# Perceiver block: queries begin with four tiles, VectorE adds in the last head, first latents roped early, absolute sums in half pieces

### What does this kernel compute?

```python
# x: (32, 32, 512), ctx: (32, 257, 128); 16 heads, K = 128, D_CQ = 384, R = 64
q_hk  = (layernorm(x) @ Wq.T).reshape(B, S, 16, 128)     # "project"
q_big = einsum('bshk,hkq->bshq', q_hk, w_kc_q)           # "compress"
q_big = rope(q_big)                                      # "products" and "add"
kv_r  = rope(ctx)                                        # "prepare"
q_r   = einsum('bshq,hqr->bhsr', q_big, W_qr)            # "reduce"
k_r   = einsum('bld,hdr->bhlr', kv_r, W_kr)              # folded: q_r @ W_kr.T is "absorb"
attn  = softmax(einsum('bhsr,bhlr->bhsl', q_r, k_r))
ctx_c = einsum('bhsl,bld->bhsd', attn, kv_r)
...
def weight_quant(w):                                     # four feed-forward weights
    scale = 1.0 / clip(mean(abs(w)), EPS)                # "absolutes": sums of |w|
    return clip(round(w * scale), -1, 1) / scale
```

### Which lines change?

Four things move. The layer norm begins with tiles 0 to 3, uses three banks, and projects the first half before tiles 4 to 7 are normed; wq and wc of head 0 are loaded earlier. In head 15 VectorE adds chunks 0 and 1, and reduce(14) and absorb(14) come behind both halves of compress(15). The buffers of the latents are set up beside the query stage (three slots instead of four), loaded after head 1's loads, and block 0 and the end rows are roped by GpSimd before head 14's additions; in the attention stage wv and wo are now loaded ahead of block 3. Each piece is loaded and summed as two halves of 1,024 columns, in one buffer of half the size: one before copy_q(h, 1), one behind exchange(h, 1).

```diff
@@ sync
                     for h in range(H):
                         if h:
                             sp.wait_ge(wq_low_done, h)
-                        sp.dma_start(wq_raw[:, :], dram["wq0"][h].rearrange("p c k -> p (c k)")).then_inc(wq_in, 16)
-                        if h:
+                            load_wq(h)
                             sp.wait_ge(wc_low_done, h)
-                        sp.dma_start(wc_raw[:, :], dram["wkcq"][h]).then_inc(wc_in, 16)
+                            load_wc(h)
...
-                        if h:
-                            sp.wait_ge(abs_done, h)
-                        sp.dma_start(piece[:, :], dram["ffw"][h]).then_inc(piece_in, 16)
+                        for k in range(2):
+                            if h or k:
+                                sp.wait_ge(abs_done, 2 * h + k)
+                            half_piece = slice(k * PIECE // 2, (k + 1) * PIECE // 2)
+                            sp.dma_start(piece[:, :], dram["ffw"][h][:, half_piece]).then_inc(piece_in, 16)
+                        if h == 1:
+                            load_latents(sp)
@@ tensor
-                    ln_tensor(pe, 0, LN_BANKS, tiles=EARLY, split=0)
-                    project(0)
-                    for h in range(H):
+                    ln_tensor(pe, 0, LN_BANKS, tiles=range(NT // 2), split=0)
+                    project(0, (0,))
+                    ln_tensor(pe, 0, LN_BANKS, tiles=range(NT // 2, NT // 2 + 2), split=0)
+                    compress(0, 0)
+                    ln_tensor(pe, 0, LN_BANKS, tiles=range(NT // 2 + 2, NT), split=0)
+                    project(0, (1,))
+                    compress(0, 1)
+                    project(1)
+                    for h in range(1, H - 1):
                         compress(h, 0)
-                        if h:
-                            reduce(h - 1)
+                        reduce(h - 1)
                         compress(h, 1)
-                        if h:
-                            absorb(h - 1)
-                        if h + 1 < H:
-                            project(h + 1)
+                        absorb(h - 1)
+                        project(h + 1)
+                    compress(H - 1, 0)
+                    compress(H - 1, 1)
+                    reduce(H - 2)
+                    absorb(H - 2)
+                    pe.wait_ge(last_added, 4)
                     reduce(H - 1)
                     absorb(H - 1)
@@ scalar
                     for h in range(H):
-                        absolutes(h)
+                        if h:
+                            absolutes(2 * h)
                         copy_q(h, 1)
+                        if h == 0:
+                            absolutes(0)
                         if h + 1 < H:
                             split_wq(h + 1)
                         exchange(h, 0)
                         if h:
                             copy_qr(h - 1)
                         exchange(h, 1)
+                        absolutes(2 * h + 1)
                         if h:
                             copy_qa(h - 1)
@@ vector
+                    def add_last(j):
+                        dve.wait_ge(rope_prod, 2 * H - 1 + j)
+                        dve.wait_ge(outer_used, 2 * H - 1 + j)
+                        for m in range(2):
+                            kept = roped[:, (H - 1) % 2, m, half(j)]
+                            dve.tensor_tensor(kept, kept, turned[:, m, half(j)], ALU.add).then_inc(last_added, 1)
...
-                        products(h, 0)
-                        products(h, 1)
+                        for j in range(2):
+                            products(h, j)
+                            if h == H - 1:
+                                add_last(j)
@@ gpsimd
                     for h in range(H):
+                        if h == H - 2:
+                            rope_latents(pool)
+                            rope_ends(pool)
...
-                            pool.wait_ge(rope_prod, n)
-                            add(0)
-                            pool.wait_ge(outer_used, n)
-                            add(1)
+                            if h < H - 1:
+                                pool.wait_ge(rope_prod, n)
+                                add(0)
+                                pool.wait_ge(outer_used, n)
+                                add(1)
@@ attention stage
-            SLOTS, KEPT, LCH = 4, 7, 2
+        SLOTS, KEPT, LCH = 3, 7, 2
...
-                    load(0)
-                    sp.dma_start(rope[:, :, :, :], dram["rope_kv"]).then_inc(rope_in, 16)
-                    sp.dma_start(end_kv[:, 0, :], dram["ctx"][:, LAST, :]).then_inc(end_in, 16)
-                    sp.dma_start(rope_end[:, :, :], dram["rope_end"]).then_inc(end_in, 16)
-                    for b in range(1, SLOTS):
-                        load(b)
                     sp.dma_start(wv[:, :, :], dram["wkckv"].rearrange("h k d -> k h d")).then_inc(w_in, 16)
                     sp.dma_start(wo[:, :, :], dram["wo0"].rearrange("h k n -> k h n")).then_inc(w_in, 16)
                     for b in range(SLOTS, B):
-                        load(b)
+                        load(sp, b)
...
-                    pool.wait_ge(rope_in, 16)
-                    prepare(0)
-                    ends()
-                    prepare(1)
+                    prepare(pool, 1)
```

More of the change, by code:

```diff
@@ L112, in build @@
         wscale = sb("wscale", [P, FW])
-        wsum = sb("wsum", [P, FW, FP])
+        wsum = sb("wsum", [P, FW, 2 * FP])
         ternary = nc.dram_tensor("ternary", (FW, FP, P, PIECE), BF16, kind="Internal").ap()
@@ L214, in ln_rows @@
             ln_count[0] = c.n
-        early_roots = (0, 7, 6, 7, 6, 7)
-        early_rows = (0, 3, 0, 3, 3, 2)
+        early_roots = (None, 7, 6, 7, 6, 7)
+        early_rows = (None, 3, 0, 3, 3, 2)
         def ln_early(dve, use, quantise=None):
@@ L227, in ln_vector @@
         def ln_vector(dve, use, quantise=None, low=None):
[L230 to L235, removed]
             first = early_rows[use] or 2
@@ L251, in low @@
                 cols = slice(t * P, (t + 1) * P)
-                dve.tensor_tensor(HT_low[:, :, cols], PS[:, banks[t % 2], :].rearrange("p (c k) -> p c k", c=DC),
+                dve.tensor_tensor(HT_low[:, :, cols], PS[:, banks[t % len(banks)], :].rearrange("p (c k) -> p c k", c=DC),
                                   HT[:, :, cols], ALU.subtract).then_inc(ln_low, 1)
@@ L279, in ln_tensor @@
                 pe.wait_ge(ln_norm, n + 1)
-                if t >= 2:
-                    pe.wait_ge(ln_ht, n - 1)
+                ring = len(banks)
+                if t >= ring:
+                    pe.wait_ge(ln_ht, n - ring + 1)
                     if split is not None:
-                        pe.wait_ge(ln_low, split * NT + t - 1)
+                        pe.wait_ge(ln_low, split * NT + t - ring + 1)
                 for c in range(DC):
-                    last = pe.transpose(PS[:, banks[t % 2], c * P:(c + 1) * P], HN[:, t % AHEAD, c * P:(c + 1) * P],
+                    last = pe.transpose(PS[:, banks[t % ring], c * P:(c + 1) * P], HN[:, t % AHEAD, c * P:(c + 1) * P],
                                         ident[:, :])
@@ L291, in ln_scalar_copy @@
                 act.wait_ge(ln_turn, use * NT + t + 1)
-                src = PS[:, banks[t % 2], :].rearrange("p (c k) -> p c k", c=DC)
+                src = PS[:, banks[t % len(banks)], :].rearrange("p (c k) -> p c k", c=DC)
                 if not integers:
@@ L306, in build, with l0_cross_queries @@
         by_batch = BIG[:, :].rearrange("p (b k) -> p b k", b=B)
-        def l0_cross_queries():
+        def l0_cross_queries(load_latents, rope_latents, rope_ends):
             stack = ExitStack()
@@ L325, in l0_cross_queries @@
                 qr = sb("qr", [P, HALF], stack=stack)
-                piece = sb("piece", [P, PIECE], stack=stack)
+                piece = sb("piece", [P, PIECE // 2], stack=stack)
                 rope = sb("rope_q_sb", [P, 2, QC, S], stack=stack)
@@ L340, in l0_cross_queries @@
                 grot_turned = sem("grot_turned")
-                rope_done = sem("rope_done")
+                rope_done, last_added = sem("rope_done"), sem("last_added")
                 qr_done, qr_copied = sem("qr_done"), sem("qr_copied")
@@ L346, in l0_cross_queries @@
                 QA_BANK = (7, 0)
-                LN_BANKS = (6, 7)
+                LN_BANKS = (5, 6, 7)
                 def big_bank(h, j, m):
@@ L359, in _, with load_wq, load_wc @@
                     x = dram["x"].rearrange("(t p) d -> p t d", p=P)
+                    def load_wq(h):
+                        sp.dma_start(wq_raw[:, :], dram["wq0"][h].rearrange("p c k -> p (c k)")).then_inc(wq_in, 16)
+                    def load_wc(h):
+                        sp.dma_start(wc_raw[:, :], dram["wkcq"][h]).then_inc(wc_in, 16)
                     for n in range(NT // 2):
@@ L363, in _ @@
```

(148 more changed lines are left out.)

### Where does the old version spend its time?

One profiled execution on the slowest core, in us unless ns is written; L12 is line 12 of the kernel. 1 busy time (PEld: TensorE's weight loads), 2 busy tenths in 40 slices (PEclk: granted clock), 3 DMA queues, 4 the chain that ended last, 5 costly groups with the idle time before them and its releaser, 6 DMA issues. The chain is left out here.

```text
span 1320.5 us, 16894 instructions
## 1 busy us (share of the span) xinstructions
PE 1143.7 (87%) x6091; PEld 804.1 (61%) x6091; DVE 842.5 (64%) x1637; ACT 663.2 (50%) x1205; POOL 427.1 (32%) x422
## 2 busy tenths in 40 slices
PE   4999999679999999899675976958599997799997
PEld 3666666357777588678552543646488873388643
DVE  5665665448887457513678997437675537657767
ACT  2555556347777521270546874655265516621363
POOL 0677776665552000150511000433055524100000
PEclk9999999879999999799798998978799998899999
DMA  4233343161000125300205000010111102026201
GB/s 140 100 123 128 106 145 107 38 216 29 29 25 1 72 104 196 123 1 0 97 3 213 1 1 0 0 33 2 65 40 48 40 16 112 1 96 207 81 8 56
DMA packets 37984, 92.62 MB, mean 70 GB/s; under 512 B 3597, under 2 KB 18253, under 8 KB 32845
## 3 DMA queue, kind: packets, MB, share of 16 engines
q1 hardware_dynamic: 37902, 91.55, 20.0%
HBM read 83.14 MB, written 8.39 MB: 69 GB/s over the span
## 5 line engine op out<-in xcount | busy, mean ns | idle before, releaser
L589 POOL TENSOR_TENSOR roped<-roped,turned 128x512 f32<-128x512 f32 x96 | 126.8, 1341 | 87.8 <-DVE turned L553 83.2
L1139 POOL MEMSET BIG<- 128x4096 f32 x8 | 27.8, 3519 | 199.5 <-DVE HN L206 199.5
L789 ACT ACTIVATE probs<-PS,nmax 128x257 f32<-128x257 f32 x128 | 59.0, 474 | 28.1 <-DVE nmax L830 28.1
L537 DVE TENSOR_TENSOR qh_low<-PS,qh 128x512 fp32r<-128x512 f32 x32 | 22.1, 690 | 75.0 <-ACT qh L469 75.0
L738 PE MATMUL PS<-kT,BIG 128*128 128x257 f32 x256 | 64.6, 398 | 2.0 <-POOL kT L698 1.2
L553 DVE TENSOR_TENSOR roped<-PS,rope_q_sb 128x512 f32<-128x512 f32 x96 | 64.2, 679 | 3.1 <-PE PS L139 3.1
L137 PE MATMUL PS<-wa_HT,wa_wqk 128*128 128x512 f32 x160 | 63.2, 395 | 1.6 <-DVE wa_HT_low L252 1.6
L830 DVE TENSOR_REDUCE nmax<-PS 128x1 f32<-128x257 f32 x128 | 47.0, 412 | 25.9 <-PE PS L738 25.6
L138 PE MATMUL PS<-wa_HT_low,wa_wqk 128*128 128x512 f32 x160 | 63.0, 393 | 0.0
L139 PE MATMUL PS<-wa_HT,wa_wqk_low 128*128 128x512 f32 x160 | 62.8, 392 | 0.0
L285 PE MATMUL PS<-ident,HN 128*128 128x128 f32 x160 | 31.4, 342 | 36.0 <-DVE HN L206 17.1
(11 more groups left out here) (303 smaller groups left out, 3296.2 us busy)
## 6 DMA issues: line engine op xcount, KB each, us to landing
piece<-in_ffw SPq DMA_DIRECT2D x16, 1024.0 KB, 5.2
wo<-in_ffw SPq DMA_DIRECT2D x8, 1024.0 KB, 6.4
wa_wo<-in_ffw SPq DMA_DIRECT2D x8, 1024.0 KB, 5.3
f_w<-ternary SPq DMA_DIRECT2D x3, 2048.0 KB, 10.9
wa_raw<-in_wqk SPq DMA_DIRECT2D x20, 256.0 KB, 2.7
wq_raw<-in_wq SPq DMA_DIRECT2D x16, 256.0 KB, 5.3
kv<-in_ctx SPq DMA_DIRECT2D x32, 128.0 KB, 2.2
wo<-in_wo SPq DMA_DIRECT2D x1, 4096.0 KB, 16.8
```

Of the source, the lines that this page charges most:

```text
L589: return pool.tensor_tensor(kept, kept, turned[:, m, half(j)], ALU.add)
L789: act.activation(probs[:, b % 2, g, 0:L], PS[:, g, 0:L], ACT.Exp, bias=nmax[:, b % 2, g:g + 1], accum_out=rsum[:, b % 2, g:g + 1]).then_in ...
```

### How fast was the old version?

| what | us |
|---|---|
| median of 3 runs | 1323.18 (1320.69 to 1326.67) |
| profiled execution, its span | 1322.24, 1320.5 |
| first project matmul; project of head 1; project of head 15 | 23.07; 38.18; 234.73 |
| exchange(0, 1) starts; exchange(14, 1) starts | 38.38; 233.77 |
| TensorE busy from 80 to 240 | 159.8 of 160 |
| last compress matmul of head 15 issued; last reduce; last absorb | 247.15; 255.35 to 259.5; 260.31 |
| first load of the attention stage; wv, wo issued | 262.81; 266.77, 267.64 |
| first scores | 272.90 |
| latent blocks 3 and 4 turned on TensorE | 281.67 and 287.37 |
| kv load, 128 KB, issue to landing | 2.2 |
| one table product on VectorE, next one starts after | 0.68, 0.60 |
| one exchange copy on ScalarE (two per half) | 0.59 |

### What was predicted before the run?

A steady query-stage head was taken to have no slack, and the new wait before wq to close a 16.0 us loop. 1323 + 27 + 2.5 (first head) - 3 (seam) = about 1349; predicted 1348 us, 8 in 10 between 1334 and 1361.

### What happened to the run time?

New time over old: 1.0415, so slower.

The changed kernel takes 1377.47 us (1375.82 to 1381.91, 3 runs) against 1323.18, a ratio of 1.0415, with a 95% interval of 1.038 to 1.045.

What follows compares the result with a forecast made beforehand.

Steps and rivals of the forecast that it cites:

- a loop round two transfers: Query stage: wq of the next head waits for a half's landing and sum; 16.0 us a head, +27 us over 14 heads.
- first half, issue to the start of its sum: Loop term: first half piece to landing, 3.4 us, given beside 5.2 for 1 MB and 2.2 for 128 KB.
- its sum, signal, issue of the second half: Loop term: sum of the first half, with its read-out, 1.05 us.
- wq to landing: Loop term: second half piece and wq behind it, 4.4 us; wq had taken 5.3 behind 1 MB.
- the third product's compress matmuls: Loop term: the compress matmuls behind the table products, 0.75 us.
- the wait for wq of head 1: Head 0: wq of head 1 waits for a sum that follows the copy of q; about 2.5 us added.
- the start with four tiles: Layer norm start: brings 1 to 2 us, lost again in head 0.
- The seam: From query stage to attention: earlier last reduce and ready latents, less the wait at block 3; -3 us in all.
- VectorE's additions: Before the last reduce: VectorE adding instead of GpSimd brings it about 3.4 us earlier.
- block 3 would give back most of the gain: Attention stage: latent block 3 queues behind 5 MB of weights; little of the 10 us at the scores is kept.
- The named way to a faster kernel: Query stage: loads land sooner, wq is never waited for, 0.3 us a head and the seam return; 1313 us; faster 0.09.
- the 0.22 us that TensorE waited for VectorE: Steady heads: third product of a head's second half waits for a bank VectorE frees; read as no slack.

### Why was the prediction right in its cause and wrong in its size?

**The cause held.** The prediction said that SyncE would issue wq of the next head only after a half piece had landed and been summed, and that this closes a loop round two transfers. That is what costs the time, and it is the main cause of the 54 us: ScalarE waited 54.1 us for wq, and TensorE 39.1 us for the products behind it. With nothing changed but the order of these loads, wq ahead of the second half piece, the whole loss was gone: 1321.88 us instead of 1377.47. With the half pieces alone in the kernel before it took 1371.81, and with whole pieces and only a wait for the sum ahead of wq 1359.52.

**The lap was mis-sized.** This is the step that failed. The forecast added up the loop, from one head's exchange (ScalarE's copy of the third chunk's halves) to the next, to 16.0 us; measured were 17.43 on average, so 14 heads cost 48.6 us instead of 27. The terms of the forecast beside one lap of 17.55 us and the mean of the 14:

| term | forecast | one lap | mean of 14 |
|---|---|---|---|
| exchange | 1.25 | 1.22 | 1.22 |
| sum of the old second half, signal | 1.05 | 1.18 | 1.18 |
| first half, issue to the start of its sum | 3.4 | 3.72 | 3.91 |
| its sum, signal, issue of the second half | 1.05 | 1.55 | 1.76 |
| wq to landing | 4.4 | 4.39 | 4.28 |
| split and low part | 1.3 | 1.27 | 1.27 |
| four products | 2.5 | 2.53 | 2.53 |
| the third product's compress matmuls | 0.75 | 1.69 | 1.28 |
| issue and semaphores | 0.3 | counted above | counted above |
| sum | 16.0 | 17.55 | 17.43 |

The 14 laps fall in three kinds, told by how long the last row's three matmuls took, and by the latents.

- In eight laps these matmuls took 0.99 to 1.09 us, and the lap took 16.91 on average, already 0.9 more than the forecast. The first half was 0.5 late against an estimate of 3.4. Its sum with the issue of the second half was another 0.5: the forecast's 4.4 us for wq was meant from the issue of the half piece ahead of it, and it ran from the issue of wq itself, 0.37 us later. The matmuls at full clock take 1.00 and not 0.75. Over 14 laps this is about 13 us, the larger part of what was missed.
- In five laps the same matmuls took 1.50 to 1.69 us, and the lap took 17.65 on average, 0.7 more; about 4 us in all. In the lap of the table TensorE had stood 2.79 us, the granted clock over the three matmuls was 0.50, and they followed each other at 0.42 us instead of 0.23, the step of 1.2 GHz instead of 2.4, right inside the loop. Over the steady heads the granted clock was 0.93, where it had been 1.00 over the same work, and with wq ahead it was 1.00 again.
- The lap of head 1 took 20.41 us, 3.5 more than those at full clock. In it SyncE issued the six loads of the latents between the second half piece and wq, which put the issue of wq 2.9 us later. The forecast had no term for them.

The last 1.1 us are the yardstick: the forecast measured the old head as 14.04 from projection to projection, and from exchange to exchange it is 13.96.

**Head 0 was far off.** Forecast were 2.5 us for the wait for wq of head 1, and nothing in sum for the start with four tiles (1 to 2 us gained and lost again); measured were 10.75 up to the exchange of head 0. The kernel with wq ahead, which keeps the new start, reached the same point 4.5 us later than the kernel before, so the wait for wq of head 1 made 6.2. With the old start put back as well the point was reached only 1.0 us later than in the kernel before, so the start itself was a loss of 3.5. The first projection does begin earlier, at 18.57 instead of 23.07. But TensorE then works in small lots with waits between. All twelve matmuls of the first projection ran at 0.43 us apart, where the kernel before had only its first six at that pace, and the second projection waited for norms that VectorE had put behind the first. The first projection still ended earlier (23.83 against 27.31); the second began at 33.77 instead of 29.92, and its last matmul was issued at 36.39 instead of 32.59, with one half of the compress done in between. The start, counted as nothing, was a loss.

**The seam did not pay.** Forecast were -3 us. The trace has the first scores gaining 7.8 us and block 3 giving back 9.5, for it now waits behind 5 MB of weights: with 0.3 regained up to the output stage, +1.4 in sum. Of the 7.8, the ready latents made 7.5 between the last absorb and the first scores. VectorE's additions brought the last reduce only 1.3 us nearer to the exchange of head 14, where 3.4 was forecast, and the reduce itself took 1.0 longer (5.18 against 4.19). That block 3 would give back most of the gain had been named, its size underrated, for the wait comes one round earlier than block 4's did. With wq ahead and block 3 loaded ahead of the weights too, the time went from 0.9991 to 0.997 of the kernel before.

**The other side.** The named way to a faster kernel, 1313 us if the wait for wq did not open, did not come to pass. 1321.88 is what the change is worth with that wait gone: a head came back by 0.19 us (13.77 against 13.96), not 0.3, and the start and the seam were small losses instead of gains. The 1313 was also low by its own terms, as 14 times 0.3 us and 3 for the seam give about 1316. And the 0.22 us that TensorE waited for VectorE, read as the sign of a head without slack, was the only such wait that the trace of the kernel before lists between 38 and 249 us.

The Trainium skill, "DMA: Bandwidth & Descriptors", section "Anatomy of one DMA — SWDGE (gpsimd) path", says that a wait on a semaphore happens on the issuing sequencer, ahead of dispatch, and that a transfer has a fixed part of about 2 us (it says so of GpSimd's path). The traces agree on SyncE's queue: wq was issued right after the second half piece, and that only after the sum of the first half, with which wq has nothing to do; and 128 KB took 2.2 us, 512 KB 3.9 and 1 MB 5.2, so that halving a piece saved only 1.3 us of 5.2.

### What carries over to other kernels?

When one engine issues all loads in one order, each wait in that order holds every load behind it, so splitting a load in two is also a decision about what stands behind the new wait. Before a transfer is cut in halves that share a buffer, list the loads behind it with the time at which each is needed, and move those that are needed soon ahead of the wait; here that was worth 55 us and needed no new memory. And when the newly opened wait lies in a loop, size the lap with each transfer's full landing time and with every issue and signal between (at full clock the laps were 0.9 us longer than the 16.0 forecast), look for loads issued once that fall inside it, and allow for a slower TensorE after it.

### What did the runs show of the hardware that was not expected?

- With one wait of about 1 to 3 us in a lap of 17, TensorE's granted clock fell in part of the laps: after a wait of 2.79 us three matmuls took 1.69 us, after one of 2.03 the same three took 1.00. The length of this wait does not tell which: after 1.94 us they took 1.50, and after 2.67 and 2.81 us they took 1.09 and 0.99.
- In the kernel with only one wait more ahead of wq, the four executions took 1356.41, 1358.23, 1360.81 and 1364.30 us at mean granted clocks of 0.946, 0.943, 0.939 and 0.937. That the clock made the difference is not shown.
- Starting TensorE earlier brought more slow matmuls here, not fewer: begun at 18.57 us, after a wait of 3.57, the first projection took 5.3 us, and six of the nine compress matmuls behind it were slow too. Begun at 23.07, after transposes with no wait over 1.01 us, it was slow for six matmuls and took 4.2. In the changed kernel the granted clock was 0.50 from 18 to 22 us and 0.67 from 22 to 26; in the kernel before the row of 22 to 26 us gives 1.00, though six matmuls ran 0.43 us apart there, so that there the pace tells more than the row:

```profile
18.00:22.00 4.00, 3.43 (x8) 2.79 (x9) 3.48 (x17) 0.00 (x0) 0.00 (x0) 0.50 0.00 0
22.00:26.00 4.00, 3.28 (x13) 2.46 (x12) 1.79 (x4) 1.12 (x3) 0.00 (x0) 0.67 0.01 2
```

These are stretches of the changed kernel; the columns are the stretch, its length, the busy time of PE, PEld, DVE, ACT and POOL with counts, the granted clock, the DMA share and GB/s.

- The same 256 KB of wq landed in 2.7 us alone, 4.2 behind 512 KB and 5.3 behind 1 MB, issued just ahead on the same queue.
